# The single blocks of a mixture-of-experts tail: a second pair of weight stages, normalising on GpSimd, another order for the last two blocks

## The chip, the cores and the metric

The program runs on one core of one Trainium2 chip. The metric is the device time of one execution in microseconds (us). Before the change the median of three executions is 471.19 us (471.03 to 471.31).

## The reference, cut to what matters

A batch of 16 x 256 rows of width 256 passes two residual blocks: a windowed cross attention with a tanh projection, then a feed-forward layer in which a router sends every row to 2 of 8 experts. The change lies in the second:

```python
scores = jnp.einsum('btd,ed->bte', x, gate_w)
topk_scores, topk_idx = jax.lax.top_k(scores, 2)
topk_probs = jax.nn.softmax(topk_scores, axis=-1)
h12 = jnp.einsum('btd,ehd->bteh', x, w12)        # D = 256 -> 2 x 512
h1, h2 = h12[..., :512], h12[..., 512:]
hidden = jax.nn.silu(h1) * h2
expert_out = jnp.einsum('bteh,edh->bted', hidden, w3)   # 512 -> 256
y = jnp.sum(total_probs[..., None] * expert_out, axis=-2)
x = x + y
```

Here `x` in the first line is the layer-normalised input, all in float32.

## The kernel before, in words

**Phase 1** (to about 145 us, lines 617 to 673 and 1475 to 1542) does the attention batch by batch, numbers the rows by expert and scatters each row with its mean, its deviation and its gates to a table `expert_rows` in HBM. The rows wait for this in the ring `x` (`xt` in the code), which nothing reads after phase 1.

**Phase 2** works on 39 slots in order: slots 0 to 31 are *pairs* (256 rows of one expert), slots 32 to 38 are *singles* (128 rows). "Block j" below is slot j. A float32 product is made of three products of rounded parts: each operand is split into a high part (rounded to `fp32r` by ScalarE) and a low part (the rest, by VectorE), and TensorE adds high x high, high x low and low x high. A single block j takes these steps:

- *Load*: SyncE's queue brings the rows into `xb` (ring of 3; `load_slot`, line 455). It waits until block j-3 has been turned and its gates copied (`keep_meta`, line 1057).
- *Normalise* (line 1049): VectorE takes the mean off and scales, 128x256.
- *Turn and split x*: TensorE transposes into `psX` (`turn_x`, line 1595), ScalarE rounds (`round_x`, 712), VectorE makes the rest (`rest_of_x`, 1062). The result is `xt2`, two deep.
- *Stage the weights*: for each half h of the hidden width ScalarE writes the high part into `stage[h]` (`stage_high`, 697) and VectorE the low part (`stage_low`, 1068), 128x1024 each. `stage[0]` and `stage[1]` are one buffer for each half: `stage_high(j, h)` waits until TensorE has finished half h of block j-1 (line 707).
- *Hidden*: `hidden_single(j, h)` (1651), six matmuls of 512 columns for each half, into `psHa` for even and `psHb` for odd j; `silu_single` (739) on ScalarE, the product with the gate side by `gated_single` (1088) on VectorE.
- *Turn and split the hidden rows*: `turn_hidden` (1663) into `psHH`, `round_hidden_single` (752), `rest_of_hidden_single` (1098).
- *Output*: `output_single` (1674), twelve matmuls of 256 columns into `psY`; ScalarE scales by the gate into `yb` (`scale_y`, 731).
- *Add*: GpSimd issues an indirect DMA that adds `yb` to the rows of `out_rows` (`add`, 570). Since two experts add to the same row, `add(k)` waits until all additions before it have landed (line 579).

The order on each engine is written out by hand. On TensorE (lines 1706 to 1719) the cycle of a single is hidden half 0 of block j, `turn_hidden(j-1)`, hidden half 1, `turn_x(j+2)`, `output_single(j-1)`. On ScalarE (785 to 799) it is `round_hidden_single(j-1)`, `stage_high(j+1, 0)`, `silu_single(j)`, `stage_high(j+1, 1)`, `round_x(j+2)`, `scale_y(j-1)`. VectorE (1452 to 1469) follows ScalarE.

Of the kernel before, what the change touches and what calls it, by code (L numbers as in the profile page):

```python
# [17 lines left out]
F32 = mybir.dt.float32  # L18
# [112 lines left out]
def build(nc, x_d, ctx_d, cond_d, len_d, wa_d, wc_d, w_d, gate_d, out_d):  # L131
# [4 lines left out]
    with ExitStack() as ctx:  # L136
# [32 lines left out]
        with ExitStack() as one:  # L169
            sb = place(one)  # L170
            sb("stage", [P, 2, 2 * DC, PAIR])
            with ExitStack() as two:
                sb = place(two)
                ht = sb("ht", [P, 2, FC, PAIR], F32R)
                sil = sb("sil", [P, 2, 2, PAIR])
                yb = sb("yb", [P, 2, 2, D])
                phase2_end = nc.sbuf_base
            sb = place(one)
# [5 lines left out]
            part = sb("part", [P, P])  # L184
            xt = sb("x", [P, XR, QT, ROW])
            lidx = sb("lidx", [P, L])
# [105 lines left out]
        stage = [stage0, stage1]  # L292
        psK = psKV[:, 0:DC * L].rearrange("p (m l) -> p m l", l=L)
# [19 lines left out]
        s_xb = [sem(f"s_xb{i}") for i in range(XB)]  # L313
        s_add = sem("s_add")
# [89 lines left out]

        def turned(n):

            return max(0, n - PAIRS)
# [106 lines left out]
        def _(pool):  # L514
# [92 lines left out]
            for k in range(3, SLOTS):  # L607
                add(k)


        @block.scalar
        def _(act):
# [138 lines left out]

            def round_hidden_single(j):
# [15 lines left out]
            for j in range(1, PAIRS):  # L768
                silu(j, 0)
                stage_high(j + 1, 0)  # L770
                round_hidden(j, 0)
                if j == 2:
                    gates(NG - 1)
                scale_y(j - 1)
                round_x(j + 1)
                silu(j, 1)
                stage_high(j + 1, 1)
                round_hidden(j, 1)
            round_x(PAIRS + 1)
            stage_high(PAIRS + 1, 0)  # L780
            scale_y(PAIRS - 1)
            silu_single(PAIRS)
            stage_high(PAIRS + 1, 1)
            round_x(PAIRS + 2)
            for j in range(PAIRS + 1, SLOTS + 1):
                if j == SLOTS - 1:
                    silu_half(j, 0)
                round_hidden_single(j - 1)
                if exists(j + 1):
                    stage_high(j + 1, 0)  # L790
                if j == SLOTS - 1:
                    silu_half(j, 1)
                elif exists(j):
                    silu_single(j)
# [8 lines left out]
        def _(dve):  # L803
# [264 lines left out]
            def stage_low(j, h):  # L1068
                if j == 0 and h == 0:
                    dve.wait_ge(s_etab, 3)  # L1070
                if j == EARLY and h == 0:
                    dve.wait_ge(s_tab, 1)
                e = dve.value_load(entry(j, 1), min_val=0, max_val=NE - 1)
                dve.wait_ge(s_sthi, 2 * j + 1 + h)
                dve.tensor_tensor(stage[h][:, 1, :, :],  # L1075
                                  w12[:, ds(e, 1), :, h * PAIR:(h + 1) * PAIR].rearrange("p a b c -> p (a b) c"),
                                  stage[h][:, 0, :, :].bitcast(F32), ALU.subtract).then_inc(s_stlo, 1)
# [15 lines left out]
            def gated_half(j, h):  # L1093
                dve.wait_ge(s_sil, 2 * j + 1 + h)
                dve.tensor_tensor(sil[:, j % 2, h, :], sil[:, j % 2, h, :], psH[j % 2][:, h, 1, :],
                                  ALU.mult).then_inc(s_hid, 1)

# [339 lines left out]
            for j in range(6, PAIRS):  # L1437
# [5 lines left out]
            normalise(PAIRS + 2)  # L1443
            rest_of_x(PAIRS + 1)
            keep_meta(PAIRS + 1)
            stage_low(PAIRS + 1, 0)
            gated_single(PAIRS)
            stage_low(PAIRS + 1, 1)
            rest_of_x(PAIRS + 2)
            normalise(PAIRS + 3)  # L1450
            keep_meta(PAIRS + 2)
            for j in range(PAIRS + 1, SLOTS + 1):
                if j == SLOTS - 1:
                    gated_half(j, 0)
                rest_of_hidden_single(j - 1)
                if exists(j + 1):
                    stage_low(j + 1, 0)
                if j == SLOTS - 1:
                    gated_half(j, 1)
                elif exists(j):  # L1460
                    gated_single(j)
                if exists(j + 1):
                    stage_low(j + 1, 1)
                if exists(j + 2):
                    rest_of_x(j + 2)
                if exists(j + 3):
                    normalise(j + 3)
                if exists(j + 2):
                    keep_meta(j + 2)


        @block.tensor
        def _(pe):
# [121 lines left out]
            def turn_x(i):  # L1595
                pe.wait_ge(s_xn, after(i))
# [54 lines left out]
            def hidden_single(j, h):  # L1651
# [4 lines left out]
                for wpart, xpart in ((0, 0), (0, 1), (1, 0)):  # L1656
                    for c in range(DC):
                        mm = pe.matmul(psH[j % 2][:, h, :, :], xt2[:, j % 2, xpart, c, 0:P],  # L1658
                                       stage[h][:, wpart, 2 * c:2 * c + 2, :], start=n == 0, stop=n == 3 * DC - 1)
# [3 lines left out]
            def turn_hidden(k):  # L1663
                pe.wait_ge(s_hlo, 2 * k)
                now = sil[:, k % 2, :, :].rearrange("p a b -> p (a b)")
                for c in range(FC):
                    if c == 0:
                        pe.wait_ge(s_hid, 2 * k + (1 if k == SLOTS - 1 else 2))
                    if c == FC // 2:
                        pe.wait_ge(s_hid, 2 * k + 2)  # L1670
                    mm = pe.transpose(psHH[:, c, :], now[:, c * P:(c + 1) * P], ident[:, :])
                mm.then_inc(s_htp, 1)

# [34 lines left out]
            output(PAIRS - 1)  # L1708
            hidden_single(PAIRS, 1)
            turn_x(PAIRS + 2)  # L1710
            for j in range(PAIRS + 1, SLOTS + 1):
                if exists(j):
                    hidden_single(j, 0)
                turn_hidden(j - 1)
                if exists(j):
                    hidden_single(j, 1)
                if exists(j + 2):
                    turn_x(j + 2)
                output_single(j - 1)

# [32 lines left out]
```

## Time and profile before

| | before |
|---|---|
| median of 3 executions | 471.19 us (471.03 to 471.31) |
| the profiled execution | 472.08 us, span 470.4 us |
| mean granted TensorE clock | 0.996 |
| TensorE busy | 450.8 us (96%) |
| VectorE busy | 347.4 us (74%) |
| ScalarE busy | 280.5 us (60%) |
| GpSimd busy | 204.2 us (43%) |
| chain that ended last | PE 87%, DVE 6%, DMA 3% |

The span runs from the first to the last instruction of one profiled execution. In it pairs run until about 420 us, singles until 462.5 us, and the last additions until the end. PE is TensorE's matmuls, PEld its weight loads, DVE is VectorE, ACT is ScalarE, POOL is GpSimd, SP is SyncE; a "q" behind a name is the engine's sequencer. The view of chosen windows gives for each stretch its length, the busy time of PE, PEld, DVE, ACT and POOL (in brackets the number of instructions), the granted clock, the busy share of the DMA engines and their GB/s. The chain of waits gives start, length and what ran; the timeline gives start, length, engine, line, operation, output and input, and in brackets how long the engine was idle before and what ended that.

### The profile page before, as it was taken

To read this page: it belongs to the slowest core of one execution; us is meant where nothing else is said; L and a number is where in the kernel's file an instruction comes from. 1 tells how busy PE (TensorE), PEld (TensorE's weight loads), DVE (VectorE), ACT (ScalarE), POOL (GpSimd) and SP (SyncE) were. 2 spreads that over 40 slices of the span, in tenths; PEclk is the share of its full clock that TensorE was granted. 3 is DMA by queue.
4 is the path that set the end of the run, shared out by engine and by line. 5 is a ranking of instruction groups with operands and counts; after the bars stand their busy time and mean duration, and the time that the engine had idled before them with its cause. 6 is when DMAs were issued, how large, how long until landed. Compare 5 with 4: busy or idle time off the path is not lost.

```text
span 470.4 us, 11085 instructions
## 1 busy us (share of the span) xinstructions
PE 450.8 (96%) x3500; PEld 432.7 (92%) x3500; DVE 347.4 (74%) x925; ACT 280.5 (60%) x527; POOL 204.2 (43%) x179
## 2 busy tenths in 40 slices
PE   6999999999999998999999999999999999998992
PEld 5898999999899998999999999999999999997882
DVE  5798787788998778766776776777677677667870
ACT  2556555556676565656656665665665666575761
POOL 3113676677757486343234224323323332433332
PEclk9999999999999999999999999999999999999998
DMA  6776789986343394425324423422532442343222
GB/s 238 262 267 169 265 253 291 330 274 195 109 132 107 58 302 102 70 47 86 54 47 68 74 48 51 88 48 47 85 57 47 61 78 36 38 67 47 36 24 34
DMA packets 39689, 55.22 MB, mean 117 GB/s; under 512 B 4432, under 2 KB 35280, under 8 KB 38608
## 3 DMA queue, kind: packets, MB, share of 16 engines
q1 hardware_dynamic: 25776, 35.49, 24.6%
q0 software_dynamic: 13296, 18.23, 22.6%
q10 hardware_dynamic: 560, 0.79, 0.5%
q8 instruction: 30, 0.49, 0.4%
q14 instruction: 27, 0.22, 0.2%
HBM read 29.44 MB, written 25.05 MB: 116 GB/s over the span
## 4 chain that ended last, share of the span: by engine, by line
PE 87%; DVE 6%; DMA 3%; issue 2%; ACT 1%; POOLq 0%; POOL 0%; ACTq 0%; DVEq 0%
PE psHa L1621 19%; PE psHb L1621 19%; PE psY L1644 19%; PE psO L1517 5%; PE psO L1541 3%; PE psX L1604 3%; PE psKV L1496 3%; PE psSE L1484 3%; PE psR L1569 2%; PE psKV L1523 2%; DMA out_rows<-yb,meta 2%; PE psHa L1658 2%; PE psXT L1551 1%; PE psHb L1658 1%; PE psX2T L1559 1%
## 5 line engine op out<-in xcount | busy, mean ns | idle before, releaser
L582 POOL DMA_INDIRECT out_rows<-yb,meta x71 | 115.8, 1631 | 189.5 <-ACT yb L736 144.7
L1075 DVE TENSOR_TENSOR stage<-w,stage 128x1024 fp32r<-128x1024 f32 x78 | 95.5, 1225 | 34.0 <-ACT stage L708 33.9
L1621 PE MATMUL psHb<-xt,stage 128*128 128x256 f32 x768 | 99.7, 286 | 0.4 <-ACT th L689 0.4
L1644 PE MATMUL psY<-w,ht 128*128 x768 | 98.0, 283 | 1.1 <-DVE ht L1085 1.1
L1621 PE MATMUL psHa<-xt,stage 128*128 128x256 f32 x768 | 97.6, 283 | 1.0 <-DVE xt L1065 1.0
L1644 PEld LDWEIGHTS psY<-w,ht 128*128 128x128 f32 x768 | 94.6, 192 | 1.5 <-issue 1.5
L1621 PEld LDWEIGHTS psHa<-xt,stage 128*128 128x128 f32 x768 | 94.4, 192 | 1.2 <-DVE xt L1065 1.2
L1621 PEld LDWEIGHTS psHb<-xt,stage 128*128 128x128 f32 x768 | 93.9, 191 | 0.5 <-issue 0.5
L708 ACT ACTIVATE stage<-w 128x1024 fp32r x78 | 82.6, 1059 | 7.2 <-issue 2.9
L555 POOL DMA_INDIRECT expert_rows<-x,idx x64 | 64.9, 1014 | 37.2 <-DVE idx L961 21.5
L1081 DVE TENSOR_TENSOR sil<-sil,psHb 128x512 f32<-128x512 f32 x32 | 22.0, 688 | 45.0 <-ACT sil L723 45.0
L723 ACT ACTIVATE sil<-psHb 128x512 f32<-128x512 f32 x32 | 19.1, 597 | 56.6 <-PE psHb L1621 56.6
L736 ACT ACTIVATE yb<-psY,meta 128x256 f32<-128x256 f32 x71 | 30.2, 471 | 26.6 <-PE psY L1644 22.6
L1085 DVE TENSOR_TENSOR ht<-sil,ht 128x512 fp32r<-128x512 f32 x64 | 43.8, 684 | 0.0
L729 ACT ACTIVATE ht<-sil 128x512 fp32r<-128x512 f32 x64 | 39.5, 617 | 4.1 <-DVE sil L1081 4.1
L568 POOL TENSOR_TENSOR rstd<-ve,mhalf 128x4 f32<-128x4 f32 (+1 forms) x18 | 20.6, 1144 | 35.6 <-DVE ve L1041 25.3
L1517 PE MATMUL psO<-wc,hT 128*128 128x256 f32 x128 | 30.9, 384 | 0.2
L723 ACT ACTIVATE sil<-psHa 128x512 f32<-128x512 f32 x32 | 19.1, 598 | 19.1 <-PE psHa L1621 19.1
L1053 DVE TENSOR_SCALAR xb<-xb 128x256 f32<-128x256 f32 x71 | 26.2, 406 | 0.0
L1517 PEld LDWEIGHTS psO<-wc,hT 128*128 128x128 f32 x128 | 23.0, 190 | 3.0 <-issue 0.3
L1065 DVE TENSOR_TENSOR xt<-psX,xt 128x512 fp32r<-128x512 f32 (+1 forms) x38 | 24.3, 639 | 1.1 <-ACT xt L717 0.6
L1081 DVE TENSOR_TENSOR sil<-sil,psHa 128x512 f32<-128x512 f32 x32 | 21.8, 680 | 1.1 <-ACT sil L723 1.1
(191 smaller groups left out, 604.1 us busy)
## 6 DMA issues: line engine op xcount, KB each, us to landing
xb<-expert_rows SPq DMA_DIRECT2D x32, 272.0 KB, 3.6
w<-w_experts SPq DMA_DIRECT2D x8, 1024.0 KB, 8.3
w<-w_experts SPq DMA_DIRECT2D x8, 512.0 KB, 5.4
out_rows<-x SPq DMA_DIRECT2D x16, 256.0 KB, 2.9
x<-x_in SPq DMA_DIRECT2D x15, 256.0 KB, 3.7
expert_rows<-tail SPq DMA_DIRECT2D x9, 272.0 KB
cx<-context SPq DMA_DIRECT2D x16, 120.0 KB, 4.2
out_rows<-yb,meta POOLq DMA_INDIRECT x71, 4.2
```

Of the source, the lines that this page charges most:

```text
L555: pool.indirect_dma_start(xs, bass.IndirectOffsetOnAxis(ap=idx[:, g % IR, k, tile:tile + 1], axis=0), xt[:, b % XR, j, :], None).then_inc( ...
L582: pool.indirect_dma_start(out_d, bass.IndirectOffsetOnAxis(ap=meta[:, k % MR, h, NE:NE + 1].bitcast(I32), axis=0), yb[:, k % 2, h, :], Non ...
L708: act.activation(stage[h][:, 0, :, :], w12[:, ds(e, 1), :, h * PAIR:(h + 1) * PAIR].rearrange("p a b c -> p (a b) c"), ACT.Copy).then_inc( ...
L723: act.activation(sil[:, h, :, :], psH[h][:, :, 0, :], ACT.Silu).then_inc(s_sil, 1)
L729: act.activation(ht[:, 0, 2 * h:2 * h + 2, :], sil[:, h, :, :], ACT.Copy).then_inc(s_hhi, 1)
L736: act.activation(yb[:, k % 2, h, :], psY[:, h, :], ACT.Copy, scale=meta[:, k % MR, h, ds(e, 1)]).then_inc(s_yb, 1 if paired(k) else 2)
L1075: dve.tensor_tensor(stage[h][:, 1, :, :], w12[:, ds(e, 1), :, h * PAIR:(h + 1) * PAIR].rearrange("p a b c -> p (a b) c"), stage[h][:, 0, : ...
L1081: dve.tensor_tensor(sil[:, h, :, :], sil[:, h, :, :], psH[h][:, :, 1, :], ALU.mult).then_inc(s_hid, 1)
L1085: dve.tensor_tensor(ht[:, 1, 2 * h:2 * h + 2, :], sil[:, h, :, :], ht[:, 0, 2 * h:2 * h + 2, :].bitcast(F32), ALU.subtract).then_inc(s_hlo, 1)
L1517: pe.matmul(psO[:, j, 0:D], hT[:, a % 2, j, c, :], wc[:, DC + c, :], start=c == 0, stop=False)
L1621: mm = pe.matmul(psH[h][:, m, side, :], stage[h][:, wpart, 2 * c + side, m * P:(m + 1) * P], xt2[:, j % 2, xpart, c, :], start=n == 0, sto ...
L1644: mm = pe.matmul(psY[:, h, :], ht[:, hpart, c, h * P:(h + 1) * P], w3_flat[:, ds(w + (wpart * W3 + c * D), D)], start=c == 0 and h == 0 an ...
```

## The change

Four things change, all in the singles and in the last pair.

1. A second pair of stages, `again[0]` and `again[1]`, lies behind phase 2's own buffers, over what phase 1 kept there, the `x` ring above all. Even-numbered singles use `again`, odd ones `stage`. `stage_high(j, h)` now waits for half h of block j-2.
2. The rows of blocks 34 to 38 are normalised by GpSimd (`normalise_single`), between two additions, and no longer by VectorE.
3. The orders of ScalarE, VectorE and TensorE from block 31 on are rewritten. TensorE does both hidden halves of block 32 and `turn_x(34)` ahead of `output(31)`.
4. The last two blocks turn, round and multiply their hidden rows in halves; half 0 goes to `psHH`, half 1 to `psX`. `output(37)` now stands ahead of the second hidden half of block 38.

The core of the diff, in the order: helpers, GpSimd, the wait of a stage and the new order on ScalarE, the new order on TensorE. VectorE's order follows ScalarE's.

```diff
+        def staged(j, h):
+            return again[h] if j >= PAIRS and (j - PAIRS) % 2 == 0 else stage[h]
+        def half_turned(h):
+            return psHH[:, 0:2, :] if h == 0 else psX[:, 0:2, 0:P]
...
+            def normalise_single(i):
+                pool.wait_ge(s_xb[i % XB], 16 * (i // XB + 1))
+                now = xb[:, i % XB, 0, :]
+                pool.tensor_scalar(now[:, 0:D], now[:, 0:D], now[:, MUCOL:MUCOL + 1], now[:, RSCOL:RSCOL + 1],
+                                   ALU.subtract, ALU.mult).then_inc(s_xn1, 1)
...
             for k in range(3, SLOTS):
                 add(k)
+                if PAIRS + 2 <= k + 5 < SLOTS:
+                    normalise_single(k + 5)
...
-                if j >= 1:
+                if j >= PAIRS + 1:
+                    act.wait_ge(s_h, 2 * (j - 2) + 1 + h)
+                elif 1 <= j < PAIRS:
                     act.wait_ge(s_h, 2 * (j - 1) + 1 + h)
-                act.activation(stage[h][:, 0, :, :],
+                act.activation(staged(j, h)[:, 0, :, :],
...
+            for j in range(PAIRS, SLOTS):
+                if j > PAIRS:
+                    scale_y(j - 2)
                 if exists(j + 1):
                     stage_high(j + 1, 0)
                 if j == SLOTS - 1:
+                    silu_half(j, 0)
+                    round_hidden_half(j - 1, 0)
+                    round_hidden_half(j - 1, 1)
+                elif j > PAIRS:
+                    round_hidden_single(j - 1)
                 if exists(j + 1):
                     stage_high(j + 1, 1)
+                    silu_single(j)
                 if exists(j + 2):
                     round_x(j + 2)
-                scale_y(j - 1)
+            scale_y(SLOTS - 2)
+            silu_half(SLOTS - 1, 1)
+            round_hidden_half(SLOTS - 1, 0)
+            round_hidden_half(SLOTS - 1, 1)
+            scale_y(SLOTS - 1)
...
             hidden_single(PAIRS, 0)
-            output(PAIRS - 1)
             hidden_single(PAIRS, 1)
             turn_x(PAIRS + 2)
-            for j in range(PAIRS + 1, SLOTS + 1):
+            output(PAIRS - 1)
+            for j in range(PAIRS + 1, SLOTS - 1):
...
+            hidden_single(SLOTS - 1, 0)
+            turn_hidden_half(SLOTS - 2, 0)
+            turn_hidden_half(SLOTS - 2, 1)
+            output_halves(SLOTS - 2)
+            hidden_single(SLOTS - 1, 1)
+            turn_hidden_half(SLOTS - 1, 0)
+            turn_hidden_half(SLOTS - 1, 1)
+            output_halves(SLOTS - 1)
```

On ScalarE at block 37, before (L755 rounds the hidden rows of block 36, L708 stages weights of block 38, L745 is the silu of block 37):

```order
L755 ACTIVATE ht<-psHH 128x4x128
L705 TENSOR_LOAD tab
L705 ISA x2
L708 ISA
L708 ACTIVATE stage<-w 128x1024
L745 ACTIVATE sil<-psHb 128x512
L705 TENSOR_LOAD tab
L705 ISA x2
L708 ISA
L708 ACTIVATE stage<-w 128x1024
```

The same place now (L786 rounds the hidden rows, L734 stages, L771 is the silu):

```order
L734 ISA
L734 ACTIVATE again<-w 128x1024
L786 ACTIVATE ht<-psHH 128x4x128
L729 TENSOR_LOAD tab
L729 ISA x2
L734 ISA
L734 ACTIVATE again<-w 128x1024
L771 ACTIVATE sil<-psHb 128x512
```

The first stage has moved ahead of the rounding, and the second ahead of the silu; both write `again`.

On TensorE at block 38, before (L1684 ends the output of block 36, L1658 is a hidden half, L1671 turns the hidden rows of block 37, and L1684 after it is the output of block 37):

```order
L1684 MATMUL psY<-w,ht 128x256 x5
L1658 MATMUL psHa<-stage,xt 128x512 x6
L1671 MATMUL psHH<-ident,sil 128x128 x4
L1658 MATMUL psHa<-stage,xt 128x512 x6
L1675 TENSOR_LOAD tab
L1684 ISA
L1684 MATMUL psY<-w,ht 128x256
```

Now (L1750 ends the output of block 36, L1701 is the first hidden half of block 38, L1720 turns block 37 in halves, L1734 is its output):

```order
L1750 MATMUL psY<-w,ht 128x256 x5
L1701 MATMUL psHa<-again,xt 128x512 x6
L1720 MATMUL psHH<-ident,sil 128x128 x2
L1720 MATMUL psX<-ident,sil 128x128 x2
L1724 TENSOR_LOAD tab
L1734 ISA
L1734 MATMUL psY<-w,ht 128x256
```

The second hidden half of block 38 no longer stands between the turn and the output of block 37; it follows that output.

On GpSimd from addition 3 to the end, now (L598 is one indirect DMA, two for a pair, L605 the normalising; before, the same stretch is 65 such DMAs in a row):

```order
L598 DMA out_rows<-yb,meta 4224x256 x54
L605 TENSOR_SCALAR xb<-xb 128x256
L598 DMA out_rows<-yb,meta 4224x256 x2
L605 TENSOR_SCALAR xb<-xb 128x256
L598 DMA out_rows<-yb,meta 4224x256 x2
L605 TENSOR_SCALAR xb<-xb 128x256
L598 DMA out_rows<-yb,meta 4224x256
L605 TENSOR_SCALAR xb<-xb 128x256
L598 DMA out_rows<-yb,meta 4224x256
L605 TENSOR_SCALAR xb<-xb 128x256
L598 DMA out_rows<-yb,meta 4224x256 x5
```

The five normalisings stand behind additions 29 to 33.

## Rows read from the trace of the kernel before

**Rows 1.** Chosen windows: length, PE, PEld, DVE, ACT, POOL busy, clock, DMA
```profile
360.00:416.00 56.00, 56.00 (x472) 56.00 (x471) 39.58 (x62) 35.64 (x57) 18.77 (x12) 1.00 0.35 52
438.50:443.80 5.30, 5.09 (x30) 4.27 (x30) 4.52 (x8) 3.61 (x7) 1.63 (x1) 1.00 0.34 47
462.50:470.40 7.90, 0.00 (x0) 0.00 (x0) 0.00 (x0) 0.47 (x1) 2.48 (x2) 0.75 0.30 34
```

**Rows 2.** Chain of waits, start, us, what: blocks 31 to 33, then block 35
```profile
423.73 1.69 PE psY L1644 x12
...
427.03 1.39 PE psHb L1658 x6
...
429.07 1.06 issue
...
438.50 1.63 PE psHb L1658 x6
440.13 0.44 PE psHH L1671 x4
440.56 1.39 PE psHb L1658 x6
441.95 0.22 PE psX L1604 x2
442.17 1.42 PE psY L1684 x12
```

**Rows 3.** Timeline, the way from one first hidden half to the next
```profile
440.65 0.60 ACT L755 ACTIVATE ht<-psHH 128x512 fp32r<-128x512 f32 x1 [1.48 <-issue]
441.30 1.06 ACT L708 ACTIVATE stage<-w 128x1024 fp32r x1
442.51 1.23 DVE L1075 TENSOR_TENSOR stage<-w,stage 128x1024 fp32r<-128x1024 f32 x1 [0.47 <-ACT stage L708]
443.84 1.62 PE L1658 MATMUL psHa<-stage,xt 128*128 128x512 f32 x6 [0.24 <-issue]
```

**Rows 4.** Timeline, the second half of block 31 on VectorE
```profile
420.52 0.69 DVE L1081 TENSOR_TENSOR sil<-sil,psHb 128x512 f32<-128x512 f32 x1 [1.98 <-ACT sil L723]
422.90 0.69 DVE L1085 TENSOR_TENSOR ht<-sil,ht 128x512 fp32r<-128x512 f32 x1
```

**Rows 5.** Timeline, the last two blocks
```profile
454.52 1.61 PE L1658 MATMUL psHa<-stage,xt 128*128 128x512 f32 x6 [0.46 <-issue]
456.16 0.38 ACT L750 ACTIVATE sil<-psHa 128x256 f32<-128x256 f32 x1 [1.01 <-PE psHa L1658]
456.58 0.42 DVE L1095 TENSOR_TENSOR sil<-sil,psHa 128x256 f32<-128x256 f32 x1 [0.41 <-ACT sil L750]
462.61 0.47 ACT L736 ACTIVATE yb<-psY,meta 128x256 f32<-128x256 f32 x1 [2.10 <-PE psY L1684]
465.97 1.55 POOL L582 DMA_INDIRECT out_rows<-yb,meta  x1 [2.54 <-DMA out_rows<-yb,meta]
```

**Rows 6.** Chain of waits from 455 us to the end
```profile
454.69 0.47 ACT yb L736
...
455.91 5.70 DMA out_rows<-yb,meta
461.61 0.27 issue
```

**Rows 7.** L582's view, 420 us on; DMA queues, 459.5 to 460 us
```profile
DMA to landing us min/median/max: 3.7/3.9/5.7
...
q8 instruction: 1, 0.02, 12.1%
```

**Rows 8.** Groups of GpSimd by shape: line, operation, count, busy us, mean ns
```profile
L568 POOL TENSOR_TENSOR rstd<-ve,mhalf 128x4 f32<-128x4 f32 x14 | 17.3, 1236 | 25.4 <-DVE ve L1041 25.3
L568 POOL TENSOR_TENSOR rstd<-ve,mhalf 128x2 f32<-128x2 f32 x4 | 3.3, 822 | 10.3 <-DVE ve L1172 10.2
...
L534 POOL TENSOR_SCALAR_AFFINE_SELECT tri<-ones 128x128 bf16<-128x128 bf16 x1 | 0.3, 294 | 0.1
```

More of the change, by code:

```diff
@@ L177, in build @@
                 phase2_end = nc.sbuf_base
+                sb("unshared", [P, 640])
+                again0 = sb("again0", [P, 2, 2 * DC, PAIR], F32R)
+                again1 = sb("again1", [P, 2, 2 * DC, PAIR], F32R)
+                again_end = nc.sbuf_base
             sb = place(one)
@@ L184, in build @@
             part = sb("part", [P, P])
+            ring = nc.sbuf_base
             xt = sb("x", [P, XR, QT, ROW])
+            assert ring <= again_end - 2 * 8192 and again_end <= nc.sbuf_base
             lidx = sb("lidx", [P, L])
@@ L292, in build @@
         stage = [stage0, stage1]
+        again = [again0, again1]
         psK = psKV[:, 0:DC * L].rearrange("p (m l) -> p m l", l=L)
@@ L750, in silu_half, with round_hidden_half @@
                 act.activation(sil[:, j % 2, h, :], psH[j % 2][:, h, 0, :], ACT.Silu).then_inc(s_sil, 1)
+            def round_hidden_half(j, h):
+                act.wait_ge(s_htp, turned(j) + 1 + h)
+                act.wait_ge(s_y, 2 * j)
+                act.activation(ht[:, 0, 2 * h:2 * h + 2, 0:P], half_turned(h), ACT.Copy).then_inc(s_hhi, 1)
             def round_hidden_single(j):
@@ L1435, in _ @@
             second_part(5)
-            for j in range(6, PAIRS):
+            for j in range(6, PAIRS - 1):
                 first_half(j)
@@ L1442, in _ @@
                 second_part(j)
-            normalise(PAIRS + 2)
+            first_half(PAIRS - 1)
+            normalise(PAIRS + 1)
+            rest_of_x(PAIRS)
+            keep_meta(PAIRS)
+            stage_low(PAIRS, 1)
+            gated(PAIRS - 1, 1)
+            rest_of_hidden(PAIRS - 1, 1)
             rest_of_x(PAIRS + 1)
             keep_meta(PAIRS + 1)
[L1446 to L1455, printed above, removed]
+            for j in range(PAIRS, SLOTS):
                 if exists(j + 1):
@@ L1595, in turn_x @@
             def turn_x(i):
-                pe.wait_ge(s_xn, after(i))
+                if i < PAIRS + 2:
+                    pe.wait_ge(s_xn, after(i))
+                else:
+                    pe.wait_ge(s_xn1, i - PAIRS - 1)
                 if i == 0:
@@ L1658, in hidden_single @@
                         mm = pe.matmul(psH[j % 2][:, h, :, :], xt2[:, j % 2, xpart, c, 0:P],
-                                       stage[h][:, wpart, 2 * c:2 * c + 2, :], start=n == 0, stop=n == 3 * DC - 1)
+                                       staged(j, h)[:, wpart, 2 * c:2 * c + 2, :], start=n == 0, stop=n == 3 * DC - 1)
                         n += 1
@@ L1664, in turn_hidden, with turn_hidden_half, output_halves @@
                 pe.wait_ge(s_hlo, 2 * k)
+                pe.wait_ge(s_hid, 2 * k + 2)
                 now = sil[:, k % 2, :, :].rearrange("p a b -> p (a b)")
                 for c in range(FC):
[L1667 to L1670, printed above, removed]
                     mm = pe.transpose(psHH[:, c, :], now[:, c * P:(c + 1) * P], ident[:, :])
                 mm.then_inc(s_htp, 1)
+            def turn_hidden_half(k, h):
+                pe.wait_ge(s_hlo, 2 * k)
+                pe.wait_ge(s_hid, 2 * k + (1 + h if k == SLOTS - 1 else 2))
+                pe.wait_ge(s_xlo, SLOTS)
+                now = sil[:, k % 2, h, :]
+                for c in range(2):
+                    mm = pe.transpose(half_turned(h)[:, c, :], now[:, c * P:(c + 1) * P], ident[:, :])
+                mm.then_inc(s_htp, 1)
+            def output_halves(k):
+                pe.reg_load(at_w3, entry(k, 2))
+                w = pe.snap(at_w3, **limit)
+                pe.wait_ge(s_yb, 2 * k)
+                n = 0
+                for h in range(2):
+                    pe.wait_ge(s_hhi, 2 * k + 1 + h)
+                    for hpart, wpart in ((0, 0), (0, 1), (1, 0)):
+                        if hpart == 1:
+                            pe.wait_ge(s_hlo, 2 * k + 1 + h)
+                        for c in range(2 * h, 2 * h + 2):
+                            mm = pe.matmul(psY[:, 0, :], ht[:, hpart, c, 0:P],
+                                           w3_flat[:, ds(w + (wpart * W3 + c * D), D)],
+                                           start=n == 0, stop=n == 3 * FC - 1)
+                            n += 1
+                mm.then_inc(s_y, 2)
             def output_single(k):
@@ L1707, in _ @@
             hidden_single(PAIRS, 0)
-            output(PAIRS - 1)
             hidden_single(PAIRS, 1)
             turn_x(PAIRS + 2)
-            for j in range(PAIRS + 1, SLOTS + 1):
-                if exists(j):
-                    hidden_single(j, 0)
+            output(PAIRS - 1)
+            for j in range(PAIRS + 1, SLOTS - 1):
+                hidden_single(j, 0)
                 turn_hidden(j - 1)
-                if exists(j):
-                    hidden_single(j, 1)
+                hidden_single(j, 1)
                 if exists(j + 2):
```

42 lines of the change are left out of this document (21 added, 21 removed).

## The prediction

> **What bounds the kernel now.** I read the page's busy shares first, then the windows by stage, then the chain of waits over the singles, then the timeline of one single and of the end. In the pairs TensorE has no gap: 56.00 us busy in 56.00 at a granted clock of 1.00 [rows 1]. The change leaves the pairs alone until block 31, so nothing moves before about 418 us. In the singles TensorE is nearly full, but its work is less than its time. The chain [rows 2] shows the work of block 35: 1.39 us for a hidden half when nothing holds it, 0.44 to turn the hidden rows, 1.39, 0.22 to turn x, 1.42 for the output, in all 4.86 us. The first hidden halves of blocks 35 and 36 start at 438.50 and 443.84 [rows 2, 3], 5.34 us apart. The 0.48 us come from a ring [rows 3]: the hidden half frees `stage[0]`, but ScalarE first rounds the hidden rows (440.65 to 441.25), then stages (441.30 to 442.36); VectorE subtracts (442.51 to 443.74); at 443.84 TensorE goes on. The end is another regime. From 462.5 us TensorE does nothing, and GpSimd is busy 2.48 us of 7.90 [rows 1]: the last two additions land one behind the other. Addition 36 goes at 455.91 and takes 5.70 us, 37 goes at about 461.9, 38 at 465.97, and the span ends at 470.4 [rows 5, 6].
>
> **The change part by part.** I call T the start of a block's first hidden half.
>
> *Transition.* The second hidden half of block 31 ends at 419.87 in both. Before, `output(31)` had to wait for the split of that half's hidden rows, which ended at 423.59, and its second part began at 423.73 [rows 2, 4]; later the second half of block 33 waited 1.06 us for its stage [rows 2]. Now work stands in the first gap: turn x(33) 0.22, two hidden halves of block 32, 2.78, so TensorE comes to `turn_x(34)` at 422.87. That needs x(33) split. Gated(31, 1) ends at 421.21 [rows 4]; rounding (0.60, taken as [rows 3]) ends at 421.87, round x, 0.38 as the equal shape in [rows 5], at 422.27, meanwhile VectorE's rest of the hidden rows, 0.69 [rows 4], ends at 422.6, and the rest of x, 0.42 as the equal shape in [rows 5], at 423.02. So `turn_x(34)` starts at 423.08, 0.2 us late, `output(31)` takes 2.88 us (twice 1.44; 1.69 less the queueing of 0.25 in [rows 2]) and T33 is 426.18. Before it was 427.03 [rows 2]. Gain 0.85 us.
>
> *Singles.* The stage of block j+1 now needs half h of block j-1, done a whole block ago. On ScalarE, counted from T: scale y 0.1 to 0.6, stage 0.65 to 1.7, round hidden (turned by 1.83) 1.95 to 2.55, stage 2.6 to 3.65, silu 3.7 to 4.3, round x to 4.7, under 4.86. On VectorE: low stage 1.85 to 3.1, rest of hidden to 3.8, low stage to 5.05, gated to 5.75, rest of x to 6.2, gates copied to 6.5; the next round begins at 4.86 + 1.85 = 6.7. The tightest of its results is the gated product, wanted by `turn_hidden` at 4.86 + 1.39 = 6.25: half a us of room. VectorE's busy time of 4.52 in 5.30 [rows 1] loses the 128x256 normalising, about 0.42 [rows 5]. So TensorE sets the pace: blocks 33 to 36 take 4.86 each, block 37, without `turn_x`, 4.64, in all 24.08, and T38 is 450.26 in place of 454.52 [rows 5]. With the 0.85 that is 4.26 us.
>
> *Normalising on GpSimd.* The trace has no such operation there. The nearest rows are the select over 128x128 at 0.29 us, and the power at 0.82 us for two and 1.24 us for four columns [rows 8], which at 0.21 us a column would be 54 us for 256. I take 0.5 us: the select does one pass over many columns, as the normalising does, with half of them, while the power is a function of its own. It is hidden as long as it is under about 2.5 us: a DMA takes 1.55 us of GpSimd and lands after 3.9 [rows 5, 7], and the next addition waits for the landing. Behind the waiting normaliser stand the next additions, and behind `turn_x` all of TensorE; for blocks 34 and 35 the x is asked for some 5 us after the rows are there, for 36 to 38 some 3 us after the addition in front.
> The Trainium skill (SBUF — State Buffer, "SBUF: two separate sides") says that a VectorE operation with two SBUF inputs and a GpSimd operation that reads SBUF lock each other out for a whole instruction. No row here shows these two side by side. By that rule a low stage could start late by the whole normalising; what that costs is the second rival.
> The Trainium skill (GPSIMD Engine Reference, "Elementwise — side-by-side cycle accounting") gives 1.03 cycles an element for short bodies; estimated from it, 256 columns at 1.2 GHz take 0.22 us and a dispatch, and the sum would be the same.
>
> *Last two blocks.* Counted from T38: hidden half 0 to 1.39, two half turns to 1.61 and 1.83. ScalarE: silu half 1.50 to 1.88, rounding 1.90 to 2.28 and to 2.67 (0.38 each as the half shape [rows 5]); here TensorE waits 0.5 us, which the old order had covered. Output(37) runs from 2.35 to 3.81 (1.42 of work), hidden half 1 to 5.20. Silu to 5.68, gated (0.42 [rows 5]) to 6.12, second turn to 6.42, rounding to 6.87, rest to 7.32, output(38) 6.42 to 7.86, scale y to 8.45 (0.12 and 0.47, from [rows 5]). From y to the start of the addition are 0.75 us (454.69 + 0.47 to 455.91 [rows 6]): addition 38 could go at T38 + 9.2, before T38 + 11.45. But additions are a chain of their own: 36 at T38 + 1.36; each waits for the landing, 3.8 and 0.27 us [rows 6, 7]: 37 at T38 + 5.43 (its y is ready for 5.18), 38 at T38 + 9.5. The second part of the gain is 11.45 - 9.5 = 1.95 us.
>
> *Sum.* 4.26 + 1.95 = 6.2 us at most. I take 0.5 off for hops between engines that the count above rounds to nothing (the old cycle showed such leftovers of 0.1 to 0.2 us a block), so 5.7 us. The profiled execution took 472.08 with a span of 470.4; it would be 466.4 with a span of 464.7. The median of the runs is 0.89 below the profiled one: 471.19 - 5.7 = 465.5.
>
> **The rivals.**
>
> *A long addition at the end.* Addition 36 took 5.70 us where 3.9 is the median [rows 6, 7], and a DMA of instructions of 0.02 MB ran at 459.5 to 460, while it was in flight [rows 7]. If the instruction fetch comes by progress in the program it comes again near the end. In the new chain 37 and 38 wait for landings by my count, so a flight of 36, 37 or 38 that takes 1.8 us more costs 1.8 us. Against it: the median flight is 3.9, and the fetch may fall between two of them. Time 465.5 + 1.8 = 467.3.
>
> *VectorE or GpSimd held by the other.* Five normalisings, each against a low stage of 1.23 us [rows 3]. If VectorE loses 0.5 us five times, the half us of room takes it and little is lost; if it loses 1.2 us for each of the three late blocks, TensorE loses about 0.7 each, 2 us: 467.5.
>
> *The pace stays.* Another ring of 5.34 us might stand behind the one removed, as the gated product, now behind both low stages on VectorE. Then the five blocks give nothing but the 1.06 us, and the gain is 0.85 + 1.06 + 1.95 less 0.5 = 3.4: 467.8. The count above gives the product half a us, so I think it unlikely.
>
> *Slower: the normaliser is a slow operation.* If it costs N, blocks 36 to 38 wait: the first N - 3.3 (its addition is issued by 431.0, its turn due at 434.3), the next two N + 1.86 - 4.86 each. The old time is met at N of about 5.2 us; at N = 6.3 the loss is 3.0 + 2 x 3.3 = 9.6 us against a gain of 6.2, that is 474.6. The 0.21 us a column of the power [rows 8] speaks for it, the select against.
>
> **How the numbers follow.** The forecast has 0.52, the long addition 0.22, the lock 0.09, the unchanged pace 0.10, the slow normaliser 0.05, something unseen that leaves the time alone 0.02. Above and below 0.2%, 0.94 us, a change of this kernel can be told from none. The first four are all faster: 0.93; same 0.02; slower 0.05. The forecast's own range is 464.8 (the full 6.2, and flights of 3.7) to 466.5. The range to hold 8 in 10 reaches over the long addition and the lock: 464.4 to 468.0.
>
> **What would show it.** In the changed profile the first hidden halves of blocks 34 to 37 should start 4.9 us apart, with no idle TensorE before them; before, 5.3. T38 should be near 450.5, the last addition go near 460. The normalising on GpSimd should show at about 0.5 us, and `turn_x` should never wait for it. Between the half turns of block 37 and its output there should be a new gap of 0.5 us. The prediction is wrong if the five blocks keep their 5.3 us, if GpSimd's normalising takes over 2.5 us, or if the last additions leave less than 1 us of the gain at the end.

## The result, and the profile after

| | before | changed |
|---|---|---|
| median of 5 executions | 471.31 us (471.03 to 471.84) | 468.26 us (468.12 to 469.19) |
| ratio | | 0.9939 (0.9925 to 0.9954) |
| profiled execution, its span | 472.08 us, 470.4 us | 468.26 us, 466.4 us |

The change gains 3.05 us. The forecast was 465.5 us, in a range of 464.4 to 468.0: the way was right, the size was forecast nearly twice too large, and the time lies outside the range. One execution in experiment 4 below ran at a granted clock of 0.83 and took 504.89 us; it is left out there.

The chain of waits of the changed kernel (start, length, what ran), from the end of the pairs through block 36 to the end:

```profile
417.34 2.90 PE psHb L1664 x24
...
423.45 0.41 PE psX L1647 x2
423.86 0.26 issue
424.12 3.13 PE psY L1687 x24
427.25 1.40 PE psHb L1701 x6
...
432.29 1.39 PE psHa L1701 x6
...
437.31 1.39 PE psHb L1701 x6
...
442.24 1.38 PE psHa L1701 x6
443.62 0.44 PE psHH L1711 x4
444.06 1.39 PE psHa L1701 x6
445.45 0.22 PE psX L1647 x2
445.67 1.43 PE psY L1750 x12
447.09 1.39 PE psHb L1701 x6
...
451.73 1.41 PE psHa L1701 x6
...
455.90 1.39 PE psHa L1701 x6
457.29 0.22 PE psHH L1720 x2
457.50 0.76 issue
458.26 0.41 PE psX L1720 x2
458.67 0.27 issue
458.94 1.72 PE psY L1734 x12
```

Block 36 (442.24 to 447.09) takes 4.85 us with nothing between its parts; before, blocks 35 and 36 came 5.34 us apart [rows 2, 3]. From T33 (427.25) to T38 (451.73) it is 24.48 us, against 27.49 before (427.03 to 454.52): the 3.01 us between them are nearly the whole gain. The two "issue" pieces at 457.50 and 458.67 are TensorE waiting in the last block. Then the additions, from the timeline:

```profile
453.11 1.56 POOL L598 DMA_INDIRECT out_rows<-yb,meta  x1 [3.06 <-ACT yb L762]
...
456.04 0.47 ACT L762 ACTIVATE yb<-psY,meta 128x256 f32<-128x256 f32 x1 [1.94 <-PE psY L1734]
...
457.95 1.55 POOL L598 DMA_INDIRECT out_rows<-yb,meta  x1 [3.28 <-DMA out_rows<-yb,meta]
...
460.78 0.47 ACT L762 ACTIVATE yb<-psY,meta 128x256 f32<-128x256 f32 x1 [1.69 <-PE psY L1734]
462.02 1.55 POOL L598 DMA_INDIRECT out_rows<-yb,meta  x1 [2.52 <-DMA out_rows<-yb,meta]
```

Addition 36 goes 1.38 us after T38, as counted. 37 waits for its landing, which took 4.6 us. 38 goes at 462.02, 3.95 us before that of the kernel before [rows 5]. Two things come together for it: y(38) is ready at 461.25, and with the 0.75 us from y to addition that the prediction counted this gives 462.00; 37 has landed at 461.67, and with 0.27 this gives 461.94. GpSimd's groups by shape give the price of the new operation:

```profile
L605 POOL TENSOR_SCALAR xb<-xb 128x256 f32<-128x256 f32 x5 | 11.4, 2271 | 1.4 <-DMA xb<-expert_rows 1.4
```

It is recorded as 2.27 us, not 0.5 (experiment 5 takes the record apart); yet the three that fall among the single blocks end 1.3 to 1.6 us before the turn of x that needs them, and TensorE does not wait.

### The profile page after: what moved, and what is told of

The parts are those of the page before. It is cut to its first block, busy times and chain, and to the rows that moved or that the text cites. A ratio compares the mean times of both kernels' runs of the same rounds, so it can differ in the third digit from the quotient of the medians.

```text
span 466.4 us, 11091 instructions
## 1 busy us (share of the span) xinstructions
PE 450.3 (97%) x3500; PEld 432.4 (93%) x3500; DVE 345.9 (74%) x922; ACT 280.6 (60%) x529; POOL 213.5 (46%) x184
## 4 chain that ended last, share of the span: by engine, by line
PE 88%; DVE 7%; DMA 1%; ACT 1%; issue 1%; POOLq 0%; SPq 0%; ACTq 0%; DVEq 0%
PE psY L1687 19%; PE psHa L1664 19%; PE psHb L1664 19%; PE psO L1557 5%; PE psO L1581 3%; PE psX L1647 3%; PE psSE L1524 2%; PE psR L1609 2%; PE psKV L1536 2%; PE psKV L1563 2%; PE psHb L1701 2%; PE psHa L1701 2%; PE psY L1750 2%; DMA leni<-length 1%; PE psX2T L1599 1%
## 5 line engine op out<-in xcount | busy, mean ns | idle before, releaser
L598 POOL DMA_INDIRECT out_rows<-yb,meta x71 | 115.6, 1628 | 174.8 <-ACT yb L762 135.7
L1110 DVE TENSOR_TENSOR stage<-w,stage 128x1024 fp32r<-128x1024 f32 x70 | 85.7, 1225 | 31.7 <-ACT stage L734 31.3
L734 ACT ACTIVATE stage<-w 128x1024 fp32r x70 | 74.0, 1059 | 6.9 <-issue 2.9
L755 ACT ACTIVATE ht<-sil 128x512 fp32r<-128x512 f32 x64 | 39.5, 617 | 4.9 <-DVE sil L1116 4.9
L1088 DVE TENSOR_SCALAR xb<-xb 128x256 f32<-128x256 f32 x66 | 24.2, 408 | 0.0
```

The source lines that it names most:

```text
L598: pool.indirect_dma_start(out_d, bass.IndirectOffsetOnAxis(ap=meta[:, k % MR, h, NE:NE + 1].bitcast(I32), axis=0), yb[:, k % 2, h, :], Non ...
L734: act.activation(staged(j, h)[:, 0, :, :], w12[:, ds(e, 1), :, h * PAIR:(h + 1) * PAIR].rearrange("p a b c -> p (a b) c"), ACT.Copy).then_ ...
L755: act.activation(ht[:, 0, 2 * h:2 * h + 2, :], sil[:, h, :, :], ACT.Copy).then_inc(s_hhi, 1)
L1110: dve.tensor_tensor(staged(j, h)[:, 1, :, :], w12[:, ds(e, 1), :, h * PAIR:(h + 1) * PAIR].rearrange("p a b c -> p (a b) c"), staged(j, h) ...
```

## The experiments

My theory after the result (A): the gain is the ring that was broken, and nothing else; the new tail gained nothing, since the 5.70 us flight of addition 36 [rows 6] was a feature of one profiled execution. The rivals: the slow normalising ate the gain (B), TensorE's order in the transition was not what helped (C), the buffer alone does it (D) or gives nothing by itself (E). All times below are medians; each ratio is to the kernel before on the same chip. T38 is read from the chain where TensorE has no gap before it, and is then 0.16 us later than the start that the timeline shows; where two kernels are compared, both are read alike.

**1. The kernel before, profiled again.** No edit.

> The kernel before, unchanged, to see a second profiled execution of it. Theory A: the flight of 5.70 us of addition 36, and so the late start of addition 37 at 461.9, belonged to that one execution; here addition 36 lands within 4.6 us, addition 37 goes when its y is ready, at 460.8, and the span is 469.3 to 469.8. Rival: the long flight comes from the program's place (instruction fetch) and returns, with a span of 470.4. Time ratio to before 1.000 either way.

471.10 us against 471.22. Span 469.8. Timeline of its end:

```profile
455.02 1.61 PE L1658 MATMUL psHa<-stage,xt 128*128 128x512 f32 x6 [0.46 <-issue]
...
456.36 1.72 POOL L582 DMA_INDIRECT out_rows<-yb,meta  x1 [3.62 <-ACT yb L736]
...
461.26 1.55 POOL L582 DMA_INDIRECT out_rows<-yb,meta  x1 [3.19 <-DMA out_rows<-yb,meta]
...
465.29 1.55 POOL L582 DMA_INDIRECT out_rows<-yb,meta  x1 [2.47 <-DMA out_rows<-yb,meta]
```

Addition 36 landed in 4.6 us and 37 went when its y was ready. T38 to addition 38 is 10.27 us here, against 11.45 in the execution I worked from, and 10.29 in the changed kernel. So the "before" of my tail term was not a typical one: no other addition 36 in these profiles flew so long.

**2. The old code for the last two blocks in the changed kernel.**

```diff
+            for j in range(PAIRS + 1, SLOTS):
                 hidden_single(j, 0)
                 turn_hidden(j - 1)
                 hidden_single(j, 1)
...
-            hidden_single(SLOTS - 1, 0)
-            turn_hidden_half(SLOTS - 2, 0)
-            turn_hidden_half(SLOTS - 2, 1)
-            output_halves(SLOTS - 2)
-            hidden_single(SLOTS - 1, 1)
-            turn_hidden_half(SLOTS - 1, 0)
-            turn_hidden_half(SLOTS - 1, 1)
-            output_halves(SLOTS - 1)
+            turn_hidden(SLOTS - 1)
+            output_single(SLOTS - 1)
```

> The changed kernel with the old code for the last two blocks (whole turns, second hidden half of block 38 ahead of output 37). Theory A: the new tail is worth nothing when addition 36 flies for its ordinary 3.8 to 4.6 us: y(38) is ready at T38 + 8.6 in place of 9.5, addition 37 goes at T38 + 6.2 and 38 at T38 + 10.3 as with the new tail; time 468.0 to 468.6. Rival, as predicted blind: the new tail is worth about 1.95 us, so this takes 470.2.

467.92 us, ratio 0.9930 (0.9917 to 0.9942): as fast as the changed kernel or a little faster. Its timeline:

```profile
457.50 1.56 POOL L598 DMA_INDIRECT out_rows<-yb,meta  x1 [3.09 <-ACT yb L762]
459.40 0.47 ACT L762 ACTIVATE yb<-psY,meta 128x256 f32<-128x256 f32 x1 [2.16 <-PE psY L1747]
461.61 1.55 POOL L598 DMA_INDIRECT out_rows<-yb,meta  x1 [2.56 <-DMA out_rows<-yb,meta]
```

The old order has y(38) ready at 459.87, against 461.25, but y(37) later (456.74, against 456.51, with T38 0.26 us sooner), and addition 38 waits for 37 to land. The new order turns that round: y(37) comes sooner and y(38) late. Addition 38 goes 10.30 us after the timeline's 451.31 here, and 10.45 us after its 451.57 in the changed kernel. The end is the same within the noise. The forecast of 470.2 falls.

**3. One pair of stages, new orders; and the second pair alone, old orders.** In the first, `staged(j, h)` gives `stage[h]` and the wait is for block j-1; the second is the kernel before with `staged`, `again` and the wait for block j-2, and nothing else.

> The changed kernel with one pair of stages for the singles (a stage waits for the same half of the block before), the new orders kept. Theory A: the second pair is what breaks the ring; here the gated product comes 0.35 us too late each time, singles 5.2 us apart, and the transition loses 1 us since the second stage of block 32 must wait for the last pair: 470.3 to 471. Rival: the new order alone (stage ahead of rounding) does it, singles 4.9 us apart and a time within 0.5 us of 468.3.

472.57 us, ratio 1.0027 (1.0018 to 1.0037): slower than the kernel before, and than the 470.3 to 471 that I expected. Timeline, first hidden halves of blocks 34 to 37:

```profile
433.79 1.55 PE L1699 MATMUL psHa<-stage,xt 128*128 128x512 f32 x6
...
439.14 1.57 PE L1699 MATMUL psHb<-stage,xt 128*128 128x512 f32 x6
...
444.63 1.56 PE L1699 MATMUL psHa<-stage,xt 128*128 128x512 f32 x6
...
449.99 1.53 PE L1699 MATMUL psHb<-stage,xt 128*128 128x512 f32 x6
```

> The kernel before with the second pair of stages alone: all orders, the normalising on VectorE and the last two blocks as before. Theory A: the ring is broken but ScalarE still rounds the hidden rows ahead of the first stage and the silu ahead of the second, so the low stage comes some 0.2 us late: singles 5.0 to 5.1 us apart, and 1.2 to 2 us of the 3 us gained: 469.2 to 469.9. Rival D: the buffer does it all, singles 4.9 us apart, 468.3 or less. Rival E: with the old orders the buffer gives nothing, 471.

471.25 us, ratio 1.0002 (0.9993 to 1.0010): no gain at all. My theory fell here, which had expected 1.2 to 2 us. Its timeline:

```profile
440.94 0.60 ACT L766 ACTIVATE ht<-psHH 128x512 fp32r<-128x512 f32 x1 [1.48 <-issue]
441.59 1.06 ACT L719 ACTIVATE again<-w 128x1024 fp32r x1
...
442.81 1.22 DVE L1086 TENSOR_TENSOR again<-w,again 128x1024 fp32r<-128x1024 f32 x1 [0.47 <-ACT again L719]
...
444.13 1.62 PE L1669 MATMUL psHa<-again,xt 128*128 128x512 f32 x6 [0.24 <-issue]
```

These are the four steps of [rows 3] with the same lengths, though the buffer `again` has long been free: ScalarE stood idle for 1.48 us, because `round_hidden_single` stands ahead of the stage in its order and waits for TensorE's turn. The ring went through ScalarE's order. With the new order and one buffer it goes through the buffer: blocks come 5.35 to 5.49 us apart. Only the two together break it.

**4. The normalising back on VectorE.**

```diff
-                if PAIRS + 2 <= k + 5 < SLOTS:
-                    normalise_single(k + 5)
...
                     rest_of_x(j + 2)
+                    if exists(j + 3):
+                        normalise(j + 3)
                     keep_meta(j + 2)
```

> The changed kernel with the normalising of blocks 34 to 38 back on VectorE. Theory A: GpSimd's 2.1 us for a normalising were nearly hidden, and VectorE has room for 0.41 us a block only just; time within 0.5 us of the changed kernel's 468.3, singles 4.9 to 5.1 us apart. Rival B: the slow normalising and its lock against VectorE's low stages is where the missing gain went; then this is 1 to 2 us faster, 466.3 to 467.3, and the singles come every 4.86 us.

468.79 us, ratio 0.9945 (0.9932 to 0.9958). No gain; B falls. In the profile blocks 34 to 37 come 4.87 us apart, so VectorE did have the room, and moving the normalising to GpSimd has no clear part in the gain. What it cost shows in the timeline:

```profile
438.91 1.23 DVE L1108 TENSOR_TENSOR again<-w,again 128x1024 fp32r<-128x1024 f32 x1 [0.60 <-ACT again L732]
439.02 2.55 POOL L598 DMA_INDIRECT out_rows<-yb,meta  x1 [2.41 <-DMA out_rows<-yb,meta]
```

An addition that starts beside a low stage needs up to 1.0 us more of GpSimd (see the last section).

**5. Each normalising done twice on GpSimd**, the first time into a scratch tile.

> The changed kernel with each of the five normalisings on GpSimd done twice, the first time into a scratch tile. Theory A: a normalising is hidden up to some 2.5 to 3 us behind its addition; two of them, 4.2 us, make GpSimd's cycle 1.6 + 0.3 + 4.2 = 6.1 us against 4.9 for three blocks, and turning x waits: about 2.5 to 3.5 us slower than the changed kernel, 470.8 to 471.8. Rival: the blocks have more room than that (rows loaded a block ahead) and the second normalising is hidden too: within 0.5 us of 468.3.

469.30 us, ratio 0.9957 (0.9945 to 0.9969): 1.0 us slower than the changed kernel, less than I expected, more than nothing. Timeline:

```profile
440.22 2.52 POOL L598 DMA_INDIRECT out_rows<-yb,meta  x1 [0.17 <-POOL xb L610]
...
442.22 2.00 POOL L608 TENSOR_SCALAR tail<-xb 128x256 f32<-128x256 f32 x1
444.21 1.21 POOL L610 TENSOR_SCALAR xb<-xb 128x256 f32<-128x256 f32 x1
```

The second of a pair takes 1.21 us. The first is recorded from a time at which the addition in front of it still runs (440.22 + 2.52 = 442.74), so some 0.5 of its 2.0 us are that addition's. The price is 1.2 us alone and 1.5 us behind an addition. With two of them additions 32 to 34 each go right behind a normalising (0.17 us, as above), and the second ends only 0.1 to 0.2 us before TensorE begins turn x(36) and x(38). The blocks that hold these turns, 34 and 36, take 5.37 and 5.14 us, in place of 5.02 and 4.85; block 35, with 0.7 us to spare, takes 4.88. T38 is 32.4 us behind the end of the pairs, against 31.5.

**6. output(31) back between the hidden halves of block 32.** One line of TensorE's order moved.

> The changed kernel with output(31) back between the two hidden halves of block 32 on TensorE; ScalarE and VectorE keep their new order. Theory C: in the transition the gain comes from ScalarE and VectorE doing the stage of block 32 before the last pair's second half (the rest of its hidden rows is ready 0.6 us sooner), not from TensorE's order; so this is the same within 0.5 us of the changed kernel's 468.3. Theory of the blind prediction: TensorE's order fills the gap, and without it output(31) waits for its second half again; 0.7 to 1 us slower, 469.0 to 469.3.

468.11 us, ratio 0.9937 (0.9924 to 0.9949): the same. In its chain output(31) starts at 420.99 and takes 2.97 us without a stop. The timeline has the rest of the last pair's second hidden half:

```profile
421.44 0.69 DVE L1120 TENSOR_TENSOR ht<-sil,ht 128x512 fp32r<-128x512 f32 x1 [0.70 <-ACT ht L755]
```

It is ready 2.75 us after the end of the pairs (419.38), against 3.72 us in the kernel before (419.87 to 423.59 [rows 4]). So C holds: what filled the old gap is that VectorE has this rest 1.0 us sooner. TensorE's new order even brought a stop of its own, the wait for the split of x(33) and 0.26 us behind it. (The profiled execution took 467.19 us, 0.9 under its median; its pairs ended 0.86 us sooner than those of the changed kernel, so I compare only what follows their end.)

**7. Both orders of TensorE given back** (2 and 6 together).

> The changed kernel with output(31) between the two hidden halves of block 32 and with the old code for the last two blocks, that is with both orders of TensorE given back. Theory A: each was worth nothing by itself (468.11 and 467.92 against 468.26), so without both the time is 467.5 to 468.2. Rival: one covers the other, and without both the gain falls by 1 us or more, 469.2.

467.82 us, ratio 0.9931 (0.9918 to 0.9943). The same again. So of the four changes neither TensorE's orders nor the code of the last two blocks gave anything, and by experiment 4 nor did GpSimd's part; what carries the gain is the second pair of stages together with the order of ScalarE and VectorE. No run took all the other parts out at once.

**8. Another order for the last two blocks.** Two of the six matmuls of block 38's second half stand ahead of output(37), and output(38) starts on its first half while the second is gated. Once on the changed kernel, once with the normalising on VectorE.

> The changed kernel with another order in the last two blocks: two of the six matmuls of block 38's second hidden half stand ahead of output(37), its first half is turned and rounded before the rest of them, and the first half of output(38) runs before the second half is turned. Theory A: the end of the changed kernel is bound by y(38), 9.5 us after T38, and the additions behind it need 9.5; with y(38) at about 8.5 the last addition goes at T38 + 9.6 in place of 10.3: 0.5 to 0.8 us faster than the changed kernel, 467.5 to 467.8. Rival: the additions' landings (4.6 us for addition 36) bind the end and nothing is gained: 468.3.

> The order of the last two blocks of the kernel above, and the normalising of blocks 34 to 38 on VectorE. Theory A: as the kernel with the normalising on VectorE alone (468.85) less the gain of the end, 468.1 to 468.4. Rival: the two do not add, since an addition is the bound in both: 468.8.

468.47 us (0.9939, 0.9927 to 0.9951) and 468.52 us (0.9942, 0.9930 to 0.9954). Timeline of the first:

```profile
460.31 0.47 ACT L762 ACTIVATE yb<-psY,meta 128x256 f32<-128x256 f32 x1 [1.33 <-PE psY L1739]
462.28 1.55 POOL L598 DMA_INDIRECT out_rows<-yb,meta  x1 [2.49 <-DMA out_rows<-yb,meta]
```

T38 is 451.85 there, so y(38) was ready 8.93 us after it, in place of 9.5; addition 38 still went at 10.4, since 36 took 4.7 us and 37 went at 458.23. The first rival was right: here the end is bound by landings. The second time lies between its two expectations and does not tell them apart.

**9. y(31) scaled ahead of the silu of block 32.** On top of 7; then, on top of 6, with the filled order of 8.

```diff
-                if j > PAIRS:
+                if j > PAIRS + 1:
                     scale_y(j - 2)
...
                     stage_high(j + 1, 1)
+                    if j == PAIRS:
+                        scale_y(PAIRS - 1)
                     silu_single(j)
```

> As the first kernel of this job (output(31) early, old last two blocks), and ScalarE scales y(31) ahead of the silu of block 32 instead of behind it. Theory A: in the kernel with output(31) early block 33 lost 0.8 us because ScalarE scaled y(31) between two stages and so rounded the hidden rows of block 32 late; now blocks 33 and 34 come 4.9 to 5.0 us apart, T38 is 30.7 us after the last pair in place of 31.3, and the time is 0.4 to 0.8 us under the first kernel's. Rival: the additions bind, and nothing is gained.

466.86 us, ratio 0.9909 (0.9895 to 0.9923): its interval is clear of the changed kernel's, and all its executions (466.59 to 467.21) lie under those of experiment 7 (467.59 to 468.57), from which it differs by this edit alone. Timeline:

```profile
426.45 1.60 POOL L598 DMA_INDIRECT out_rows<-yb,meta  x1 [2.59 <-ACT yb L762]
...
431.23 1.55 PE L1697 MATMUL psHa<-again,xt 128*128 128x512 f32 x6
...
436.10 1.56 PE L1697 MATMUL psHb<-stage,xt 128*128 128x512 f32 x6
```

The addition of block 31 goes at 426.45; in the changed kernel it went at 429.01. From then on no addition starts behind a low stage, and additions 33 to 38 land in 3.7 to 3.8 us. From the end of the pairs (420.11) to T38 (450.50) it is 30.4 us, in the changed kernel 31.3 (420.24 to 451.57) and in experiment 7 31.2 (419.85 to 451.04), by the same rows. How much of the gain is TensorE's and how much the additions' was not told apart.

> The fastest kernel so far (output(31) early, y(31) scaled ahead of the silu of block 32) with the filled order of the last two blocks in place of the old one. There the additions run at their y until 37, which went at 456.68 with its y ready at 455.9, and 38 waited 0.8 us for 37 to land. Theory A: the filled order makes y(37) ready 0.6 us sooner, addition 37 follows 36 at once, if 36 lands in 3.8 us, and the time is 0.3 to 0.6 us under 466.86: 466.3 to 466.6. Rival: addition 36 meets an instruction fetch again and takes 4.6 us or more, and the time is 466.9 or over, as the filled order gave nothing on the changed kernel.

466.84 us, ratio 0.9907 (0.9890 to 0.9923): nothing more. Addition 36 took 4.4 us with an instruction fetch beside it. That is the rival's way, though both its numbers (4.6 us or more, 466.9 or over) were just missed.

## Why the prediction was right or wrong

*The ring.* Right in the term that carries the change: a block was forecast at 4.86 us (4.64 for the last), and blocks 34 to 37 took 5.02, 4.93, 4.85 and 4.64. The reading of [rows 3] was right too, but it named two conditions, the buffer and the rounding ahead of the stage, and never asked whether either sufficed. Experiment 3 shows that the whole gain hangs on both; the rival "the pace stays" looked for a third one.

*What failed first: the base of the tail.* The step "11.45 - 9.5 = 1.95 us" took T38 to addition 38 from an execution in which addition 36 flew 5.70 us. A second profile of the same kernel gives 10.27. The sign was in the numbers I had: the profiled execution was 0.89 us over the median, I wrote that down, and then took a difference of spans off the median as if every execution had the long flight. The long flight also stood in my text as a rival for the changed kernel only. That is 0.9 us of the miss of 2.8; another 0.2 is the time outside the span, 1.86 us in the profiled execution after the change and 1.68 before, which is scatter: in the executions of the kernel before it lies between 1.69 and 1.86.

*What failed second: the tail after.* The wait of 0.5 us ahead of output(37) came as forecast (0.50). But I counted y(38) at T38 + 8.45; it was ready at 9.52. Each piece of TensorE behind a wait took more than its share of a full stream: output(37) 1.83 us in place of 1.46, the turn of the second half 0.41 in place of 0.22, 0.27 before output(38), and 1.72 in place of 1.44. And output(37) now stands ahead of block 38's second half, which delays y(38) against the old order by 1.0 us; I compared it with my old figure for the addition, never with the old y(38), ready at T38 + 8.56 (462.61 + 0.47 less 454.52 [rows 5]). The new order can send addition 38 no sooner than y(38) and 0.75 us, T38 + 10.27, whatever the flights; the old one sent it at T38 + 10.27 in experiment 1. The term is worth nothing, as experiment 2 shows, and "less than 1 us of the gain at the end" was one of my own signs of being wrong.

*What failed third: the transition.* Forecast 0.85 us; T33 came 7.01 us after the pairs' end (420.24), 6.31 forecast and 7.16 before. The wait itself was right: `turn_x(34)` starts 3.21 us after the pairs' end, as counted. What I counted too short is the work behind it, as in the tail: the turn took 0.41 us in place of 0.22, 0.26 before output(31), and 3.13 in place of 2.88. So 0.15 us was gained, and 0.4 less than forecast came from the pace of blocks 33 to 35. Experiment 6 shows that the order on TensorE was not the cause of any gain.

*The sum.* Addition 38 was forecast at 459.76 and went at 462.02. The difference of 2.26 us is 0.37 (the pairs ended later in this execution), 0.70 (transition), 0.40 (pace) and 0.79 (tail); 0.5 was allowed for. With the 0.9 and 0.2 from the base that is the miss.

*Normalising on GpSimd.* Forecast 0.5 us, and hidden below 2.5. It is 1.2 to 1.5 us, recorded as 2.27, and it is hidden. The price failed and the margin saved the forecast, which is luck: 0.5 was taken from an operation of another kind. Twice the work, 2.4 us and more, cost 1.0 us, where by my bound of 2.5 it would have been hidden and by the rival's count (N - 3.3 for the first late block, N + 1.86 - 4.86 for the next two) nothing is lost up to N = 3.0. So the threshold is lower than I put it, since the additions come late first. The estimate of 0.22 us and a dispatch from the Trainium skill (GPSIMD Engine Reference, "Elementwise — side-by-side cycle accounting") is too low for this form as well.

*The lock of VectorE and GpSimd.* It is there, but small on VectorE's side: in the changed kernel the low stage beside a normalising took 1.50 us in place of 1.23 once. On GpSimd's side one normalising, with the low stage of 441.37 beside it, took 2.87 us in place of some 2.0. Nothing on TensorE waited for either.

*The long addition.* Partly so: addition 36 took 4.6 us in the changed kernel.

## What to carry to other kernels

A wait in a ring can have two causes at once, a buffer that is not free and an instruction that stands ahead of it in an engine's order; for each edit that is to break a ring, ask what the ring looks like if only that edit is made. A profile is one execution: where it differs from the median by more than the effect that is sought, find the wait that makes it different before any term is built on it. And where a chain of DMAs sets the end, earlier results are worth nothing once the chain binds; experiment 9, which started it earlier, was the only one that gained.

## What the runs showed of the hardware

*GpSimd's instruction of an indirect DMA takes longer behind a VectorE operation with two SBUF inputs.* It takes 1.55 us when alone. Beside a low stage it takes longer by the overlap less 0.1 us, in each of the five clear cases: kernel before at 429.03 (low stage 428.80 to 430.03, overlap 1.00) 2.42 us; changed kernel at 435.00 (overlap 0.52) 1.96; normalising on VectorE at 439.02 (1.12) 2.55, at 444.18 (0.77) 2.19 and at 448.88 (0.98) 2.42. The changed kernel's timeline:

```profile
431.41 1.50 DVE L1110 TENSOR_TENSOR again<-w,again 128x1024 fp32r<-128x1024 f32 x1
431.94 2.06 POOL L605 TENSOR_SCALAR xb<-xb 128x256 f32<-128x256 f32 x1
...
434.29 1.23 DVE L1110 TENSOR_TENSOR stage<-w,stage 128x1024 fp32r<-128x1024 f32 x1 [0.25 <-ACT stage L734]
...
435.00 1.96 POOL L598 DMA_INDIRECT out_rows<-yb,meta  x1 [1.00 <-DMA out_rows<-yb,meta]
```

The fourteen profiles hold 42 additions from 419 us on that began while such an operation still had 0.2 us or more to run; 41 of them took 1.55 us and the overlap, less 0.06 to 0.12. The order of starts decides: a low stage that starts after the DMA's instruction does not slow it (the addition at 430.92, with the low stage of 431.41, took 1.57 us), nor did the low stage of the 42nd, which began only 0.04 us ahead of its addition (1.58 us). Nor is such a low stage slowed (444.25, beside the addition of 443.85: 1.23 us). A VectorE operation that reads PSUM does not do it: 144 additions that began with 0.3 to 0.7 us of one left took at most 1.59 us. In the pairs a few additions took longer than this rule gives (one at about 180 us 2.8 us in thirteen profiles and 3.5 in the other); that stays open. The Trainium skill (SBUF — State Buffer, "Who interferes with whom") tells of this contention for GpSimd instructions that read SBUF; the DMA instruction behaves here as one of them. The same section infers that such an operation leaves the making of descriptors alone; for this indirect DMA the times above say otherwise.

*An addition with a fetch of instructions beside it often lands late.* In the single blocks of thirteen profiles (that of experiment 5 has no landings), 51 additions whose instruction took at most 1.7 us, with neither a fetch nor a load of rows beside them, landed in 3.6 to 3.9 us. For 17 others a packet on queue q8 began 1 us or more after their start; they landed in 3.8 to 5.7 us, with a median of 4.4. For four more it began earlier, and they landed in 3.8 to 3.9. The DMA queues of the changed kernel from 455 to 456 us, in the flight of addition 36:

```profile
q8 instruction: 1, 0.02, 8.6%
```

Those of the kernel before from 460.5 to 461 us, at the end of the long flight of its addition 36:

```profile
q0 software_dynamic: 3, 0.00, 4.7%
```

In the kernel before the packet of the fetch ran from 459.59 to 460.56 us; all but three packets of the addition had ended by 459.98, and those three began from 460.54 on, one behind the other. In the changed kernel it ran from 455.13 to 456.51; all but nine had ended by 456.50, and those nine came one at a time until 457.27. That the fetch holds one DMA engine, with those packets behind it, fits the rows but was not tested.
